# First attention stage: the copy of the transposed second norm moves from VectorE to ScalarE

### Which function is being tuned?

```python
x = x + tanh(g_xattn[0]) * L0_xattn(layernorm(x), ctx, ctx, ...)     # 16 heads of 32, 77 keys
xn2 = layernorm(x)
logits = xn2 @ router_w + router_b                                    # 8 experts
x = x + tanh(g_ffn[0]) * experts(xn2, logits)
x = x + tanh(g_xattn[1]) * L1_xattn(layernorm(x), ctx)
x = x + tanh(g_ffn[1]) * L1_ffn(layernorm(x))
```

### What does the change do?

ScalarE takes the two copies of each step from `t_ps` to `x2T`, after it has written the high parts of the output and ahead of the high parts of the incoming norm. VectorE no longer does them. The copies signal the same semaphore as before.

```diff
@@ scalar
                         act.activation(oT[:, 0, 2 * i:2 * i + 2], m_bank(*u).rearrange("p (a b) -> p a b", b=W2),
                                        ACT.Copy).then_inc(o_hi, 1)
+                if late:
+                    for j in range(2):
+                        u = ("n", s - 2, j)
+                        act.wait_ge(t_full, t_at[u] + 1)
+                        act.activation(x2T[:, :, j * P:(j + 1) * P], quads(t_bank(*u)), ACT.Copy).then_inc(n_free, 1)
                 if front:
                     for j in range(2):
                         u = ("x", s + 1, j)
@@ vector
                                           oT[:, 0, 2 * i:2 * i + 2].bitcast(F32), ALU.subtract).then_inc(o_free, 1)
-                if late:
-                    for j in range(2):
-                        u = ("n", s - 2, j)
-                        dve.wait_ge(t_full, t_at[u] + 1)
-                        dve.tensor_copy(x2T[:, :, j * P:(j + 1) * P], quads(t_bank(*u))).then_inc(n_free, 1)
                 if mid:
                     softmax_sum(0)
                     softmax_in(1)
```

### Where does the old version spend its time?

One profiled execution on the slowest core, in us unless ns is written; L12 is line 12 of the kernel. 1 busy time (PEld: TensorE's weight loads), 2 busy tenths in 40 slices (PEclk: granted clock), 3 DMA queues, 4 the chain that ended last, 5 costly groups with the idle time before them and its releaser, 6 DMA issues. The chain is left out here.

```text
span 1875.6 us, 26104 instructions
## 1 busy us (share of the span) xinstructions
PE 1621.5 (86%) x9212; PEld 1260.0 (67%) x9212; DVE 1093.5 (58%) x1834; ACT 780.0 (42%) x1393; POOL 586.3 (31%) x544
## 2 busy tenths in 40 slices
PE   7599999999749999998999999466656799999997
PEld 5477777787538888876788888344435676666664
DVE  3567787778463445432233333268875767777675
ACT  2144444434224222213343444145554665666653
POOL 0133333333224444515502000344403432234440
PEclk9699999999769999999999999756667899999998
DMA  3112222221189899934533333586631112111002
GB/s 126 46 62 86 79 74 80 85 79 63 57 308 313 284 327 323 325 131 154 171 106 112 105 108 107 185 305 238 243 135 68 46 45 68 68 68 67 34 13 90
DMA packets 108604, 252.38 MB, mean 135 GB/s; under 512 B 15411, under 2 KB 15411, under 8 KB 104296
## 3 DMA queue, kind: packets, MB, share of 16 engines
q1 hardware_dynamic: 65656, 121.98, 19.5%
q0 software_dynamic: 17056, 67.12, 9.9%
q10 hardware_dynamic: 25808, 62.14, 9.3%
HBM read 147.13 MB, written 101.97 MB: 133 GB/s over the span
## 5 line engine op out<-in xcount | busy, mean ns | idle before, releaser
L1223 PE MATMUL e_u_ps<-e_w,e_xeT 128*128 128x512 f32 x1596 | 395.1, 400 | 10.5 <-DVE e_xeT L1128 10.5
L1223 PEld LDWEIGHTS e_u_ps<-e_w,e_xeT 128*128 128x128 f32 x1596 | 294.4, 190 | 73.7 <-DVE e_w L1177 8.7
L1936 PE MATMUL b_f_ps<-b_xdT,w1q 128*128 128x512 f32 x1024 | 257.2, 407 | 11.6 <-DVE b_h L1841 9.6
L1936 PEld LDWEIGHTS b_f_ps<-b_xdT,w1q 128*128 128x128 f32 x1024 | 193.9, 192 | 65.8 <-DVE b_h L1841 18.5
L1774 POOL TENSOR_TENSOR b_h<-b_h,b_srow 128x512 f32<-128x512 f32 x112 | 143.7, 1343 | 247.0 <-ACT b_srow L1795 247.0
L1234 PE MATMUL e_y_ps<-e_w,e_hT 128*128 128x512 f32 x798 | 209.3, 404 | 3.8 <-DVE e_hT L1159 2.1
L1234 PEld LDWEIGHTS e_y_ps<-e_w,e_hT 128*128 128x128 f32 x798 | 142.9, 189 | 30.5 <-issue 4.0
L1802 ACT ACTIVATE b_h<-b_f_ps,cb,cw 128x512 f32<-128x512 f32 x128 | 105.2, 822 | 126.7 <-PE b_f_ps L1936 126.4
L1838 DVE SCALAR_TENSOR_TENSOR b_h<-b_f_ps,cw,b_h 128x511 f32<-128x511 f32 x128 | 95.9, 749 | 88.8 <-ACT b_h L1802 88.5
L452 POOL TENSOR_TENSOR prob<-prob,ri 128x1232 f32<-128x1232 f32 x32 | 74.5, 2328 | 129.6 <-DVE ri L547 129.6
L1913 PE MATMUL b_o_ps<-w2q,b_h 128*128 128x512 bf16 x448 | 107.1, 394 | 0.0
(11 more groups left out here) (221 smaller groups left out, 2735.3 us busy)
## 6 DMA issues: line engine op xcount, KB each, us to landing
e_xe<-slots_in_scratch SPq DMA_DIRECT2D x69, 256.0 KB
experts_out_scratch<-e_ye ACTq DMA_DIRECT2D x69, 256.0 KB, 2.0
xin<-in_x SPq DMA_DIRECT2D x16, 512.0 KB, 3.6
xres<-in_x SPq DMA_DIRECT2D x16, 512.0 KB, 3.8
x_scratch<-x SPq DMA_DIRECT2D x32, 256.0 KB, 2.0
xn_scratch<-xn SPq DMA_DIRECT2D x32, 256.0 KB, 2.1
e_xe<-xn_scratch SPq DMA_DIRECT2D x32, 256.0 KB
e_fraw<-in_w1T ACTq DMA_DIRECT2D x8, 1024.0 KB
```

What stands on the lines that cost most here:

```text
L1223: mm = pe.matmul(u_ps[:, i], xeT[:, pa, k], w[:, par, pb, k * 2 * HID:(k + 1) * 2 * HID], start=(k == 0 and (pa, pb) == PASSES[0]), stop=( ...
L1936: mm = pe.matmul(f_ps[:, u % RING], w1q[:, k, m * P:(m + 1) * P], xdT[:, part, k], start=(k == 0 and part == 0), stop=(k == KD - 1 and par ...
```

### What were the times without the change?

| | before |
|---|---|
| median of 3 runs | 1873.45 us |
| the profiled execution's own time | 1877.17 us |
| its span | 1875.6 us |
| PE busy | 1621.5 us (86%) |
| DVE busy | 1093.5 us (58%) |
| ACT busy | 780.0 us (42%) |
| POOL busy | 586.3 us (31%) |
| mean granted TensorE clock | 0.906 |

### Did it help?

The changed kernel takes 1841.3 us (median of 4 runs, 1837.35 to 1842.99) against 1872.45 us before (4 runs, 1865.45 to 1873.76).

What follows compares the result with a forecast made beforehand. TensorE was taken to bound a step of the first attention, about 26.9 us; 13 steps of 0.9 us are 11.7 us, plus about 1 us in the last three steps, 12 to 13 us: 1861.0 us, range 1853.0 to 1868.5.

Steps and rivals of the forecast that it cites:

- the hole, a wait of TensorE for the copies, lengthens each step: First attention, after the second scores: TensorE waits 1.55 us for VectorE's copy in 13 steps, 20.2 us; half a microsecond stays.
- the transposes and the work behind them move up by 0.8 to 1.0 us and that this reaches the next step whole: First attention: banks come free earlier, so transposes, router matmul and output projection move up 0.8 to 1.0 us, reaching the next step.
- The last steps: Three last steps of the first attention: the router matmul waits 3.9 us for the copy; about 1 us gained there.
- ScalarE has room for the copies: First attention: ScalarE's copies, 0.6 us each, follow its high parts, and it still reaches the incoming norm's transposes before they finish.
- the sum "13 steps of 0.9 us": First attention: 13 steps, each 0.9 us shorter, give 11.7 us of the 12 to 13 us forecast.
- The way to the other side: First attention: ScalarE's copies delay probabilities or queries about 0.5 us per step, or denser matmuls lower the clock; about 1880 us.
- nothing waits for the 1.28 us which VectorE gains: First attention: VectorE gains 1.28 us by giving up the copies, and nothing waits for that time.

### Why was the prediction wrong in size?

**What made the kernel faster.** Before the change TensorE stood idle for 1.55 us in 13 steps of the first attention, ahead of the transposes of the incoming norm, until VectorE had copied the transposed second norm out of the PSUM bank that the next transposes need. ScalarE empties the bank earlier, and the hole is 0.60 us. That gave two things: 1.05 us per step directly (13.65 us), and an end to the fall of the granted TensorE clock that followed the hole in 11 of the 13 steps and cost 1.49 us each (16.4 us). The second is the larger part of the 31.15 us between the medians, and the prediction did not have it. Filling the hole with useless matmuls, or removing it with the copies still on VectorE, ended the falls too; stretching it again with idle copies on ScalarE brought them back.

**That the hole, a wait of TensorE for the copies, lengthens each step: right.** It was forecast to shrink from 1.55 to about half a microsecond and came out at 0.60 us.

**That the transposes and the work behind them move up by 0.8 to 1.0 us and that this reaches the next step whole: right, slightly low.** A step of the kernel before without a fall of the clock takes 25.44 us, one after the change 24.39. The last steps, in which the router's product waited for the copies, gave 1.1 us, where about 1 was forecast.

**That ScalarE has room for the copies: right.** After the change ScalarE is done with the copies in time: it waits 0.32 us for the incoming norm's transposes before it writes their high parts. Even one and a half further copies on ScalarE cost only the hole that they made and the clock.

**The step that failed: the sum "13 steps of 0.9 us".** It priced the hole by its length alone, and put a gain from the clock at nothing without a reason, by taking the durations behind the hole as fixed. They were not: the eight transposes behind the hole took 1.62 us in the step that was read, while eight of the same shape took 1.09 us earlier in that step, and the output projection behind them took 6.46 us, against 5.87 us in the steps in which the clock stayed up. The granted clock over the 2.6 us behind the hole read 0.58, and was 1.00 over the 6.2 us ahead of it. With a term for the clock, 11 x 1.49 = 16.4 us, beside its own 12 to 13 us, the sum would have been about 29 us and the time about 1845 us. With the measured 1.05 us per step and 1.1 us in the last steps it is 31.2 us, and about 1842 us.

**The way to the other side: the reverse of what happened.** The prediction feared that ScalarE's other work would come late, or that denser matmuls would lower the granted clock. ScalarE's did not, as said. Denser work kept it up: with five useless products put into the hole and the copies left on VectorE, the kernel took 1852.98 us against 1874.86 us for the kernel before on the same chip, and the clock stayed at 1.00 in all 13 steps.

**That nothing waits for the 1.28 us which VectorE gains: nearly right.** With the copies kept on VectorE but done ahead of the low parts of the output, the kernel took 1844.02 us, close to the 1841.3 us of the change. The engine matters little; when the bank comes free matters. The step there is 0.32 us longer than with the copies on ScalarE, and TensorE waits 0.58 us in it for VectorE to read the projection's result.

**What the rival cause was, and why it falls.** VectorE's load or its PSUM reads could have slowed TensorE. With VectorE relieved as in the change, but the hole stretched again to 1.50 us by useless copies on ScalarE, the clock fell in 9 of 13 steps and the time was 1865.42 us. So the hole brings most of the loss back, 24 of the 31 us, without VectorE.

The Trainium skill's page "TensorE: Matmul & The Clock Gate" says, in Part 1, The HAM clock gate, that TensorE's clock is held at half by default and that activity releases it, so the clock is 1.2 or 2.4 GHz. The traces agree: over the 2.6 us behind the hole the granted clock read 0.58 in a step with a fall and 1.00 in one without, and with the hole filled by work it stayed at 1.00. The same page of the Trainium skill, in the section "A second HAM failure mode: psum-queue depth-cycling", describes short idle times between groups of matmuls, frequent enough to make the clock swing between its levels. The traces agree: behind holes of 1.09 to 1.55 us it fell in 7 to 11 of 13 steps.

Open: whether the fall needs only the idle time, or also the thin work around it (the scores use 32 rows of the array, in 32 short matmuls); no run changed that. How many steps fall was counted in one traced execution of each kernel. Fourteen executions of the kernel before spread from 1862.95 us at a mean granted clock of 0.916 to 1881.05 us at 0.906, so the count of falls may well differ between executions; the one whose trace was read took 1877.17 us, and the split of the median's 31.15 us into hole and clock is that of the traces. The time after the attention is 2.9 us shorter in the trace after, which no step explains; the runs of the kernel before spread over more than that.

### What carries over to other kernels?

A wait on TensorE is worth more than its length if the clock falls behind it: before summing, compare the durations of one shape ahead of the hole and behind it, and read the granted clock over both. If the rows behind the hole are slow, add the difference to the sum for each time that it occurs. And when one bank is waited for, the order in the emptying engine's queue can matter as much as the engine: the same copies moved up on VectorE gave nearly the same.

### What did the runs show of the hardware?

A hole of 1.55 us is enough to lower the granted clock, but not each time. By length of the hole, the steps of 13 in which the clock fell were 0 at 0.60 us, 7 at 1.09 us, 9 at 1.50 us and 11 at 1.55 us, and 0 with the hole filled but for 0.26 us. That is one traced execution of each, so 9 and 11 are not to be told apart. One fall mostly cost 1.49 to 1.53 us, at each of the three lengths of hole that had one. Where in the step the low clock begins drifts: in the first steps of the kernel before, the eight transposes take 1.94, 1.81, 1.60 and 1.29 us, and the projection behind them 5.88, 6.23, 6.50 and 6.81 us, so what the transposes win the projection loses.
